# Factorization with the Gram matrix on partitions 0 to 63 and the top block on partitions 64 to 127

## The chip, the cores and the metric

The kernel runs on 1 core of one Trainium2 chip. The metric is the device time of one execution in microseconds. All numbers are float32. Engines: PE is TensorE, DVE is VectorE, ACT is ScalarE, POOL is GpSimd, SP is SyncE.

## What is computed

Two blocks follow each other on x (16 sequences of 128 tokens with 144 channels), both steered by one condition vector for each sequence. First a transformer block with adaptive layer norm (16 heads of 9 channels, MLP of 576), then a rotation inside a 64-dimensional subspace:

```python
# block 1
ada = silu(c) @ W_ada + b_ada            # shift, scale, gate for attention and for the MLP
h = layernorm(x) * (1 + scale_msa) + shift_msa
x = x + gate_msa * attention(h)          # softmax(q k^T / 3) v, then W_proj
h = layernorm(x) * (1 + scale_mlp) + shift_mlp
x = x + gate_mlp * (gelu(h @ W_fc1 + b_fc1) @ W_fc2 + b_fc2)
# block 2
U, _ = qr(P)                             # P is 144 x 64
A = skew(silu(cond) @ W.T + b)           # 64 x 64 for each sequence
R = expm(A)
z = x @ U                                # b t n, n d -> b t d
x = x + (z @ R - z) @ U.T
```

The change concerns only the factorization behind U. It depends on P alone, needs 64 steps one after another, and is spread between the attention work.

## The kernel before

**Stages.** A start (loads, modulations, transposed weights), a loop `attention(b)` for b = 0 to 17 that pipelines the sequences (iteration b scores sequence b, weighs b-1 with its values, closes b-2 and prepares b+1), then the MLP and the rotation for four groups of four sequences. Every engine has a program of its own that is issued in written order. Semaphores are the only links.

**The factorization.** A tile `Z` [128 x 192] holds three blocks of 64 columns: the Gram matrix G = P^T P, an identity that collects the row operations, and the top 64 x 64 block B of P. All of it stands twice, in partitions 0 to 63 and again in 64 to 127. One elimination clears a column below its pivot: row k is spread over all partitions by a matmul with a column of `ident` (result in PSUM bank 7), a column of factors is made from the column of Z, and Z gets the row times the factors added. The step on G (pivot, `rec`, factors `cG`) has no sign rule. The step on B for the same k needs `rec` of G's step (its inverse square root `root`, and `nroot2` = -2 root) and the factors `cG`, so B runs one step behind G.

**Where the steps stand.** Three steps (`FIRST`) stand in the start. The others have slots `STEPS[b, q]`, q = 0 to 3 in each iteration b = 0 to 15 (iterations 4, 9 and 14 have no slot q = 3). In PE's program `step(b, q)` issues `step_rows(k)`: first it waits for the step before, then one matmul for the row of G (L1438, 65 columns) and one for the row of B (L1442, 64 columns at first, 1 at the end). Both use the whole array, 128 x 128, and each makes two records in the trace. The slots' neighbours in PE's program: q = 0 stands between the scores (L1364, tiles of 32 rows) and the weighing with values (L1392, tiles of 32 columns), q = 1 between the transposes of Osb (L1402, whole array) and those of keys and queries (L1333, whole array), q = 2 behind the exponential's products where an iteration has some (L1196, 64 x 64 tiles, two at a time) or behind L1392, and ahead of L1408, q = 3 between the transposed scores (L1376, 32-row tiles) and the projection (L1413, whole array).

In DVE's program `eliminations(k)` (L883 to L914) makes nine operations in that slot: L893 `rec`, L896 `c`, L898 sign, L901 `cG`, L904 pivot, L908 Z of G, L911 `w`, L912 `cB`, L914 Z of B. Around them, in each iteration: two maxima over scores (L967, 1.2 us each, ahead of q = 0 and q = 2), statistics and division (L924, L931, L932, behind q = 1), normalization (L865, behind q = 2), the gate (L920, behind q = 3), and in some iterations parts of the exponential. In POOL's program every slot has three operations: L412 `root`, L413 `nroot2`, L417 `zm` (the masked column of B). PE's transposes `heads_back` (L1402) write the same bank 7 and so also wait until DVE has done the step of slot q = 0.

## Time and profile before

| what | us |
|---|---|
| runs, median | 314.9 |
| runs, lowest to highest | 307.4 to 317.55 (3 runs) |
| span of the profiled execution, first to last instruction | 304.4 |
| busy: PE, DVE, ACT, POOL | 270.9, 211.4, 130.3, 105.1 |
| chain of work that ended last, by engine | PE 73%, DVE 17%, issue 5%, ACT 2% |

The span leaves out what lies ahead of the first instruction and behind the last, so a run's time is longer; the lowest run is 3.0 us above it, the median 10.5 us. In the page a busy engine is not yet one that sets the time. The chain of work that ended last goes back from the last instruction, at each step to what released it; a piece of PE there counts from the end of the instruction before to its own end.

### The profile page before, as it was taken

Reading aid. Unit: us, or ns where it says so; the run is one execution under the profiler, and the core shown is the slowest. Engines: PE = TensorE matmul, PEld = TensorE weight load, DVE = VectorE, ACT = ScalarE, POOL = GpSimd, SP = SyncE. Lnnn points to the kernel's source line nnn. Section 1 sums busy time; section 2 is a strip of 40 time slices with the busy share of each in tenths; the row PEclk is TensorE's granted clock in tenths of the full one; section 3 lists DMA queues with packets and bytes.
Section 4 is the critical chain, followed back from the end, with each engine's and each line's share of the span. In section 5 each row is a group of like instructions: output and inputs, shape, how many; then the busy total and the mean of one; then the engine's idle time right before and its main releaser. Section 6 shows DMA issues by size and latency. Waiting matters only on the chain.

```text
span 304.4 us, 8835 instructions
## 1 busy us (share of the span) xinstructions
PE 270.9 (89%) x3215; PEld 196.3 (64%) x3215; DVE 211.4 (69%) x947; ACT 130.3 (43%) x274; POOL 105.1 (35%) x298
## 2 busy tenths in 40 slices
PE   1897999988999989989997898999888699999994
PEld 1666555666767767677775677777665434775983
DVE  6128876997787988899976776766784466732553
ACT  2114254545545544555544455554543245341221
POOL 7412242543432432455423234322334387300000
PEclk9999799999999999999999999999997989999999
DMA  7938000000000000000000000000000000000013
GB/s 212 252 69 278 37 8 7 11 10 8 3 2 2 3 0 2 2 4 3 2 2 3 0 2 2 3 2 3 2 3 0 2 2 0 4 0 0 2 41 116
DMA packets 9779, 8.44 MB, mean 28 GB/s; under 512 B 2064, under 2 KB 9334, under 8 KB 9608
## 3 DMA queue, kind: packets, MB, share of 16 engines
q1 hardware_dynamic: 9380, 7.11, 8.4%
q10 hardware_dynamic: 356, 0.75, 0.8%
q8 instruction: 27, 0.44, 0.6%
q14 instruction: 16, 0.13, 0.1%
HBM read 6.40 MB, written 1.20 MB: 25 GB/s over the span
## 4 chain that ended last, share of the span: by engine, by line
PE 73%; DVE 17%; issue 5%; ACT 2%; POOL 1%; ACTq 1%; DVEq 0%
PE banks L1438 6%; PE banks L1599 5%; PE banks L1328 5%; PE banks L1364 5%; PE banks L1333 5%; PE banks L1583 4%; PE banks L1329 4%; PE banks L1376 4%; PE banks L1196 4%; PE banks L1442 4%; PE banks L1392 4%; DVE qstk L967 2%; PE banks L1413 2%; PE banks L1402 2%; DVE cB L912 2%
## 5 line engine op out<-in xcount | busy, mean ns | idle before, releaser
L412 POOL TENSOR_TENSOR root<-rec,mhalf 128x1 f32<-128x1 f32 x63 | 34.5, 548 | 133.9 <-DVE Z L908 133.9
L967 DVE TENSOR_REDUCE qstk<-banks 128x8 f32<-128x1024 f32 x32 | 39.0, 1220 | 3.2 <-PE banks L1364 3.0
L551 ACT ACTIVATE E<-banks 128x1024 f32<-128x1024 f32 x32 | 32.8, 1025 | 6.5 <-PE banks L1376 6.1
L1438 PE MATMUL banks<-Z,ident 128*128 128x65 f32 x126 | 25.6, 286 | 7.5 <-DVE Z L914 7.0
L893 DVE RECIPROCAL rec<-banks 128x1 f32<-128x1 f32 x63 | 10.2, 162 | 31.5 <-PE banks L1442 28.2
L1438 PEld LDWEIGHTS banks<-Z,ident 128*128 128x128 f32 x126 | 19.5, 192 | 15.9 <-issue 10.5
L1376 PEld LDWEIGHTS banks<-QM,KT 32*128 32x128 f32 x512 | 17.4, 186 | 14.6 <-issue 14.6
L1376 PE MATMUL banks<-QM,KT 32*128 32x128 f32 x512 | 23.5, 298 | 1.2 <-issue 1.2
L1364 PE MATMUL banks<-KT,QT 32*128 32x128 f32 x512 | 23.2, 295 | 1.0 <-DVE wskT L714 0.9
L1442 PE MATMUL banks<-Z,ident 128*128 128x64 f32 (+62 forms) x126 | 22.9, 262 | 0.4 <-DVE Z L914 0.4
L1392 PE MATMUL banks<-E,V 128*32 128x128 f32 x512 | 21.1, 283 | 1.4 <-DVE tmp L920 0.7
L1364 PEld LDWEIGHTS banks<-KT,QT 32*128 32x128 f32 x512 | 17.3, 185 | 7.1 <-issue 7.1
L1442 PEld LDWEIGHTS banks<-Z,ident 128*128 128x128 f32 x126 | 19.2, 192 | 0.6 <-issue 0.6
L1333 PE MATMUL banks<-ident,qstk 128*128 128x128 f32 x128 | 19.2, 273 | 0.0
L1599 PE MATMUL banks<-wfc2a,gT 128*128 128x144 f32 x128 | 18.6, 288 | 0.0
L1599 PEld LDWEIGHTS banks<-wfc2a,gT 128*128 128x128 f32 x128 | 16.7, 190 | 2.3 <-issue 2.3
L908 DVE SCALAR_TENSOR_TENSOR Z<-banks,cG,Z 128x64 f32<-128x64 f32 x63 | 17.6, 279 | 0.0
L914 DVE SCALAR_TENSOR_TENSOR Z<-banks,cB,Z 128x63 f32<-128x63 f32 (+62 forms) x63 | 15.8, 251 | 2.2
L509 ACT ACTIVATE hT<-banks,mod 128x128 f32<-128x128 f32 (+1 forms) x32 | 12.5, 444 | 11.3 <-PE banks L1315 11.3
L1328 PE MATMUL banks<-wqkv,hT 128*128 128x432 f32 x32 | 16.9, 611 | 0.0
L1583 PE MATMUL banks<-hT1q,wfc1a 128*128 128x512 f32 x32 | 16.7, 620 | 0.0
L901 DVE TENSOR_SCALAR cG<-Z,rec,negmask 128x1 f32<-128x1 f32 x63 | 16.7, 265 | 0.0
(248 smaller groups left out, 606.2 us busy)
## 6 DMA issues: line engine op xcount, KB each, us to landing
gates<-gates_dram SPq DMA_DIRECT2D x1, 2304.0 KB, 9.9
x_all<-in_x_dram SPq DMA_DIRECT2D x4, 288.0 KB, 6.3
out_dram<-x_all SPq DMA_DIRECT2D x8, 144.0 KB, 2.0
wskew<-in_L_cond_W_dram SPq DMA_DIRECT2D x4, 283.5 KB
A<-v SPq DMA_DIRECT2D x63, 4.0 KB
wada<-in_L_cond_W_ada_dram ACTq DMA_DIRECT2D x1, 432.0 KB
wfc1a<-in_L_cond_W_fc_dram SPq DMA_DIRECT2D x1, 288.0 KB
wfc2a<-in_L_cond_W_fc_dram SPq DMA_DIRECT2D x1, 288.0 KB
```

The source lines that it names most:

```text
L412: link(nc.gpsimd.tensor_tensor(root[:, at], rec[:, at], mhalf[:, 0:1], ALU.pow))
L551: nc.scalar.activation(E[:, g, :, :, :].rearrange("p r j t -> p r (j t)"), scored(g), ACT.Exp).then_inc(s_E, 1)
L967: nc.vector.tensor_reduce(qstk[b % 2][:, 8 * g:8 * g + 8, D:D + 1].rearrange("p (j r) a -> p r (j a)", r=4), scored(g).rearrange("p r (j m ...
L1328: mm(bank[4][:, 0:3 * C], hT1[:, :], wqkv1[:, :], start=True, stop=False)
L1333: ins = pe.transpose(dst[:, 128 * j:128 * j + 128], stack[:, 4 * j:4 * j + 4, :].rearrange("p h s -> p (h s)"), ident[:, :])
L1364: ins = mm(bank[r][:, 128 * j:128 * j + 128], QT[rows, 2 * g + j, :], KT[b % 3][rows, 2 * g + j, :], start=True, stop=True)
L1376: ins = mm(bank[r][:, 128 * j:128 * j + 128], KT[b % 3][rows, 2 * g + j, :], QM[rows, 2 * g + j, :], start=True, stop=True)
L1392: ins = mm(bank[6][own, cols], weights[:, first:first + 32], E[:, g, 2 * (i % 2) + p, i // 2, :], start=(p == 0), stop=(p == 1))
L1438: mm(bank[7][:, cols], ident[:, k:k + 1].to_broadcast([128, 128]), Z[:, cols], start=True, stop=True).then_inc(s_Grow, 1)
L1442: mm(bank[7][:, cols], ident[:, k - 1:k].to_broadcast([128, 128]), Z[:, cols], start=True, stop=True).then_inc(s_Brow, 1)
L1583: mm(bank[k][:, :], wfc1a[:, 128 * k:128 * k + 128], hT1q[Q % 2][:, :], start=True, stop=False)
L1599: mm(dst, gT[Q % 2][:, k, cols], wfc2a[:, k, :], start=(k == 0), stop=False)
```

## The change

- Z becomes [128 x 128]. Partitions 0 to 63 hold G and the identity (128 columns), partitions 64 to 127 hold B behind one leading column of ones, that is shifted by one. Nothing stands twice.
- The row of G's step k and the row of B's step k-1 are spread by two matmuls of 64 x 64 tiles, one in each half of the partitions, into the same 65 columns of bank 7, and one set of six DVE operations on all 128 partitions makes both steps. The halves differ by tiles of one number a partition: `flip`, `shift` and `noted` are zero below and hold -2 root, root and -cG in the upper half.
- POOL carries what the upper half needs across: `shift` and `flip` from `rec`, then `noted` from `coef`. So a slot has four POOL operations instead of three, two of them wait inside the DVE step, and `zm` waits for the end of the step. POOL also waits now for the end of each of its own operations where it had run on.
- P is loaded once and not twice (two DMAs fewer), five small memsets are added at the start, and the two reductions behind the scales of U become four.

```diff
-        Z = sb("Z", [128, 3 * RD])
-        rec = sb("rec", [128, RD])
-        root, nroot2 = sb("root", [128, RD]), sb("nroot2", [128, RD])
+        Z = sb("Z", [128, 2 * RD])
+        zm, shift, flip, noted = (sb(n, [128, 1]) for n in ("zm", "shift", "flip", "noted"))
...
-            for p in range(2):
-                sp.dma_start(p1[:, p, :], P[0:C1, :]).then_inc(s_ldP, 16)
-                sp.dma_start(p2[:, p, :], P[C1:C, :]).then_inc(s_ldP, 16)
+            sp.dma_start(p1[:, :], P[0:C1, :]).then_inc(s_ldP, 16)
+            sp.dma_start(p2[:, :], P[C1:C, :]).then_inc(s_ldP, 16)
...
-            def square_root(k):
-
-                wait(pool, s_Gstep, k + 1)
-                at = slice(k, k + 1)
-                link(nc.gpsimd.tensor_tensor(root[:, at], rec[:, at], mhalf[:, 0:1], ALU.pow))
-                nc.gpsimd.tensor_tensor(nroot2[:, at], root[:, at], mtwo[:, :], ALU.mult).then_inc(s_root, 1)
             def masked_column(k):
-                wait(pool, s_Bstep, k)
-                nc.gpsimd.tensor_tensor(zm[:, :], Z[:, k + 2 * RD:k + 2 * RD + 1], negmask[:, k:k + 1],
-                                        ALU.mult).then_inc(s_zm, 1)
+
+                if k > 0:
+                    wait(pool, s_step, k)
+                nc.gpsimd.tensor_tensor(zm[:, :], Z[:, k:k + 1], below[:, k:k + 1], ALU.mult).then_inc(s_zm, 1)
+                pool.wait_ge(s_zm, k + 1)
+
+            def handed_up(k):
+
+                pool.wait_ge(s_rec, k + 1)
+                link(nc.gpsimd.tensor_tensor(shift[upper64, :], rec[lower, :], mhalf[lower, 0:1], ALU.pow))
+                nc.gpsimd.tensor_tensor(flip[upper64, :], shift[upper64, :], mtwo[upper64, :], ALU.mult).then_inc(s_root, 1)
+                pool.wait_ge(s_root, k + 1)
+                pool.wait_ge(s_coef, k + 1)
+                nc.gpsimd.tensor_tensor(noted[upper64, :], coef[lower, :], mone[lower, :], ALU.mult).then_inc(s_noted, 1)
+                pool.wait_ge(s_noted, k + 1)
...
                     if STEPS.get((b, q), RD) < RD - 1:
-                        square_root(STEPS[b, q])
-                        masked_column(STEPS[b, q])
+                        handed_up(STEPS[b, q])
+                        masked_column(STEPS[b, q] + 1)
...
             def eliminations(k):
-                G, B = k < RD - 1, k > 0
-                ...
+                kk, cols = slice(k, k + 1), columns_left(k)
+                pivots = bank[7][:, kk]
+                dve.wait_ge(s_row, k + 1)
+                wait(dve, s_root, k)
+                link(TS(turned[:, :], pivots, 0.0, flip[:, :], ALU.is_ge, ALU.mult))
+                link(STT(apart[:, :], pivots, shift[:, :], turned[:, :], ALU.subtract, ALU.subtract))
+                wait(dve, s_noted, k)
+                dve.wait_ge(s_zm, k + 1)
+                nc.vector.reciprocal(rec[:, :], apart[:, :]).then_inc(s_rec, 1)
+                got_c = lk.mark(STT(c[:, :], pivots, noted[:, :], zm[:, :], ALU.mult, ALU.add))
+                dve.wait_ge(s_rec, k + 1)
+                lk.need(got_c)
+                STT(coef[:, :], c[:, :], rec[:, :], noted[:, :], ALU.mult, ALU.subtract).then_inc(s_coef, 1)
+                dve.wait_ge(s_coef, k + 1)
+                STT(Z[:, cols], bank[7][:, cols], coef[:, :], Z[:, cols], ALU.mult, ALU.add).then_inc(s_step, 1)
...
-                nc.vector.tensor_reduce(usc[:, 0:1], dG[:, :], AX.X, ALU.add).then_inc(s_dred, 1)
-                nc.vector.tensor_reduce(usc[:, 1:2], dB[:, :], AX.X, ALU.add).then_inc(s_dred, 1)
+                for p in range(2):
+                    own = slice(RD * p, RD * p + RD)
+                    nc.vector.tensor_reduce(usc[own, 0:1], dG[:, :], AX.X, ALU.add).then_inc(s_dred, 1)
+                    nc.vector.tensor_reduce(usc[own, 1:2], dB[RD:2 * RD, :], AX.X, ALU.add).then_inc(s_dred, 1)
...
             def step_rows(k):
 
                 rows_read(k)
-                if k < RD - 1:
-                    cols = slice(k, RD + k + 1)
-                    mm(bank[7][:, cols], ident[:, k:k + 1].to_broadcast([128, 128]), Z[:, cols],
-                       start=True, stop=True).then_inc(s_Grow, 1)
-                if k > 0:
-                    cols = slice(2 * RD + k - 1, 3 * RD)
-                    mm(bank[7][:, cols], ident[:, k - 1:k].to_broadcast([128, 128]), Z[:, cols],
-                       start=True, stop=True).then_inc(s_Brow, 1)
+                cols = slice(k, RD + min(k + 1, RD))
+                for own, at in ((slice(0, RD), k), (slice(RD, 2 * RD), max(RD + k - 1, RD))):
+                    ins = mm(bank[7][own, cols], ident[own, at:at + 1].to_broadcast([RD, RD]), Z[own, cols], start=True, stop=True)
+                ins.then_inc(s_row, 1)
```

Here is PE's order in the kernel before, from the scores of an iteration to its keys' transposes, with the slots q = 0 and q = 1:

```order
L1364 MATMUL banks<-KT,QT 128x128 x8
L1438 MATMUL banks<-Z,ident 128x65
L1442 MATMUL banks<-Z,ident 128x39
L1392 MATMUL banks<-E,V 32x128 x8
L1328 MATMUL banks<-wqkv,hT 128x432
L1329 MATMUL banks<-wqkv,hT 128x432
L1376 MATMUL banks<-QM,KT 128x128 x8
L1402 MATMUL banks<-ident,Osb 128x128 x2
L1438 MATMUL banks<-Z,ident 128x65
L1442 MATMUL banks<-Z,ident 128x38
L1333 MATMUL banks<-ident,kstk 128x128 x4
```

The same place on PE in the changed kernel:

```order
L1367 MATMUL banks<-KT,QT 128x128 x8
L1440 MATMUL banks<-Z,ident 64x65 x2
L1395 MATMUL banks<-E,V 32x128 x8
L1331 MATMUL banks<-wqkv,hT 128x432
L1332 MATMUL banks<-wqkv,hT 128x432
L1379 MATMUL banks<-QM,KT 128x128 x8
L1405 MATMUL banks<-ident,Osb 128x128 x2
L1440 MATMUL banks<-Z,ident 64x65 x2
L1336 MATMUL banks<-ident,kstk 128x128 x4
```

Nothing changes its place; two matmuls of the whole array become two on quarter tiles. One step on DVE before, with the semaphores that each operation waits for:

```order
L893 RECIPROCAL rec<-banks 128x1 [waits s_Grow,s_Brow]
L896 SCALAR_TENSOR_TENSOR c<-banks,cG,zm 128x1 [waits s_zm]
L898 TENSOR_SCALAR cB<-banks,nroot 128x1 [waits s_root]
L901 TENSOR_SCALAR cG<-Z,rec,negmask 128x1 [waits o_dve]
L904 SCALAR_TENSOR_TENSOR w<-cB,root,banks 128x1 [waits o_dve]
L908 SCALAR_TENSOR_TENSOR Z<-banks,cG,Z 128x64 [waits o_dve]
L911 RECIPROCAL w<-w 128x1 [waits o_dve]
L912 SCALAR_TENSOR_TENSOR cB<-c,w,cG 128x1 [waits o_dve]
L914 SCALAR_TENSOR_TENSOR Z<-banks,cB,Z 128x42 [waits o_dve]
```

And one step on DVE in the changed kernel:

```order
L905 TENSOR_SCALAR turned<-banks,flip 128x1 [waits s_root,s_row]
L906 SCALAR_TENSOR_TENSOR apart<-banks,shift,turned 128x1 [waits o_dve]
L909 RECIPROCAL rec<-apart 128x1 [waits s_zm,s_noted,o_dve]
L910 SCALAR_TENSOR_TENSOR c<-banks,noted,zm 128x1
L913 SCALAR_TENSOR_TENSOR coef<-c,rec,noted 128x1 [waits o_dve,s_rec]
L915 SCALAR_TENSOR_TENSOR Z<-banks,coef,Z 128x64 [waits s_coef]
```

Three operations are gone, all but `c` depend on the one just ahead, and POOL's results (`s_root`, `s_noted`, `s_zm`) are wanted at the first and the third. POOL's part of one slot in the changed kernel (before it was L412, L413, L417):

```order
L419 TENSOR_TENSOR shift<-rec,mhalf 64x1 [waits s_rec,s_zm]
L420 TENSOR_TENSOR flip<-shift,mtwo 64x1 [waits o_pool]
L423 TENSOR_TENSOR noted<-coef,mone 64x1 [waits s_coef,s_root]
L413 TENSOR_TENSOR zm<-Z,below 128x1 [waits s_step,s_noted]
L429 MEMSET qstk 128x16 [waits s_qmT,s_zm]
```

All four stand in one line behind one another now, and what follows on POOL stands behind `zm`, which waits for the end of the DVE step.

## Rows read from the trace of the kernel before

**Rows 1.** Stretches: start:end, its length, busy of each engine, PEclk, DMA, GB/s.

```profile
56.00:223.00 167.00, 152.89 (x2321) 117.36 (x2320) 134.64 (x607) 83.47 (x178) 60.25 (x186) 1.00 0.01 3
223.00:231.00 8.00, 5.88 (x85) 4.15 (x85) 5.45 (x30) 4.51 (x8) 3.72 (x9) 1.00 0.00 1
231.00:236.00 5.00, 4.45 (x42) 2.98 (x42) 2.41 (x11) 1.92 (x5) 1.06 (x4) 0.66 0.00 0
```

**Rows 2.** The chain in order of time, 196 to 208 us: start, length, what.

```profile
196.93 2.08 PE banks L1196 x64
199.01 0.36 PE banks L1438 x2
...
201.10 0.14 issue
201.23 0.41 PE banks L1438 x2
201.64 0.18 PE banks L1442 x2
201.82 0.35 PE banks L1413 x2
...
203.72 0.36 PE banks L1438 x2
204.08 0.18 PE banks L1442 x2
...
207.51 0.17 PE banks L1438 x2
207.68 0.17 PE banks L1442 x2
```

**Rows 3.** The chain in iteration 9, where no step stands between L1376 and L1413.

```profile
147.08 0.44 PE banks L1413 x2
```

**Rows 4.** The chain: first of the pieces that the sum counts, and the last L912.

```profile
28.89 0.23 DVE cB L912
...
29.58 0.41 PE banks L1438 x2
...
65.83 0.41 PE banks L1438 x2
...
200.61 0.23 DVE cB L912
```

**Rows 5.** DVE and POOL in order of time, 223 to 227 us: start, length, engine, line.

```profile
223.50 0.17 DVE L893 RECIPROCAL rec<-banks 128x1 f32<-128x1 f32 x1
...
224.49 0.55 POOL L412 TENSOR_TENSOR root<-rec,mhalf 128x1 f32<-128x1 f32 x1 [2.81 <-DVE Z L908]
...
224.77 0.22 DVE L914 SCALAR_TENSOR_TENSOR Z<-banks,cB,Z 128x2 f32<-128x2 f32 x1
...
225.12 0.19 POOL L413 TENSOR_TENSOR nroot<-root,mtwo 128x1 f32<-128x1 f32 x1
...
225.69 0.21 DVE L898 TENSOR_SCALAR cB<-banks,nroot 128x1 f32<-128x1 f32 x1
...
225.98 0.21 DVE L904 SCALAR_TENSOR_TENSOR w<-cB,root,banks 128x1 f32<-128x1 f32 x1
...
226.23 0.16 DVE L911 RECIPROCAL w<-w 128x1 f32<-128x1 f32 x1
226.43 0.22 DVE L912 SCALAR_TENSOR_TENSOR cB<-c,w,cG 128x1 f32<-128x1 f32 x1
```

**Rows 6.** In order of time: DVE's step of slot q = 0, then PE's L1402.

```profile
151.54 0.24 DVE L914 SCALAR_TENSOR_TENSOR Z<-banks,cB,Z 128x23 f32<-128x23 f32 x1
...
152.44 0.44 PE L1402 MATMUL banks<-ident,Osb 128*128 128x128 f32 x2
```

**Rows 7.** Groups by line and shape: busy us, mean ns of one, idle before.

```profile
L908 DVE SCALAR_TENSOR_TENSOR Z<-banks,cG,Z 128x64 f32<-128x64 f32 x63 | 17.6, 279 | 0.0
...
L402 POOL TENSOR_TENSOR rstd<-rstd,mhalf 128x4 f32<-128x4 f32 x8 | 8.7, 1085 | 0.7
...
L1196 PE MATMUL banks<-Xm,Ym 64*64 64x64 f32 x128 | 4.6, 220 | 0.9 <-ACT QT L527 0.9
```

More of the change, by code:

```diff
@@ L123, in adaln_block_then_rotation @@
         upper = sb("upper", [128, RD])
-        negmask = sb("negmask", [128, RD])
+        below = sb("below", [128, RD])
         zeros = sb("zeros", [128, 128])
@@ L170, in adaln_block_then_rotation @@
         PT = sb("PT", [RD, C])
-        Z = sb("Z", [128, 3 * RD])
-        rec = sb("rec", [128, RD])
-        root, nroot2 = sb("root", [128, RD]), sb("nroot2", [128, RD])
-        zm = sb("zm", [128, 1])
-        cG = sb("cG", [128, RD])
-        cB, c, w = sb("cB", [128, 1]), sb("c", [128, 1]), sb("w", [128, 1])
-        dG, dB, usc = sb("dG", [128, RD]), sb("dB", [128, RD]), sb("usc", [128, 4])
+        Z = sb("Z", [128, 2 * RD])
+        zm, shift, flip, noted = (sb(n, [128, 1]) for n in ("zm", "shift", "flip", "noted"))
+        turned, apart, rec = sb("turned", [128, 1]), sb("apart", [128, 1]), sb("rec", [128, 1])
+        c, coef = sb("c", [128, 1]), sb("coef", [128, 1])
+        dG, dB, usc = sb("dG", [RD, RD]), sb("dB", [128, RD]), sb("usc", [128, 4])
         v = sb("v", [B, NSK + 1])
@@ L224, in adaln_block_then_rotation @@
                              "s_pr", "s_x1", "s_st1"))
[L225 to L226 removed]
+        s_zm, s_row, s_rec, s_coef, s_step, s_root, s_noted = (
+            sem(n) for n in ("s_zm", "s_row", "s_rec", "s_coef", "s_step", "s_root", "s_noted"))
         s_diag, s_dred, s_usc, s_ETp, s_ET, s_UTp, s_UT, s_Up, s_U, s_Mp, s_M = (
@@ L382, in _ @@
                 diagonal(eye2[own, :], own)
-            for own in (lo, hi):
-                below_diagonal(negmask[own, :], own, -1.0)
+            below_diagonal(below[lo, :], lo, 0)
+            below_diagonal(below[hi, :], hi, -1)
+            make(nc.gpsimd.memset(below[hi, 0:1], 0.0), k_id)
             for own in (lo, hi):
@@ L648, in _ @@
             fill(mtwo[:, :], -2.0)
+            fill(mone[:, :], -1.0)
+            for t in (shift, flip, noted):
+                fill(t[:, :], 0.0)
+            fill(Z[:, :], 0.0)
             fill(v[:, 0:1], 0.0)
@@ L883, in eliminations @@
             def eliminations(k):
-                G, B = k < RD - 1, k > 0
-                if B:
-                    j, jp = bass.ds(k - 1, 1), bass.ds(k - 1 + 2 * RD, 1)
-                    bkk = bank[7][:, jp]
-                    dve.wait_ge(s_Brow, k)
-                if G:
-                    kk = bass.ds(k, 1)
-                    dve.wait_ge(s_Grow, k + 1)
-                    got_rec = lk.mark(nc.vector.reciprocal(rec[:, kk], bank[7][:, kk]))
-                if B:
-                    wait(dve, s_zm, k)
-                    got_c = lk.mark(STT(c[:, :], bkk, cG[:, j], zm[:, :], ALU.mult, ALU.subtract))
-                    wait(dve, s_root, k)
-                    got_sign = lk.mark(TS(cB[:, :], bkk, 0.0, nroot2[:, j], ALU.is_ge, ALU.mult))
@@ L899, in eliminations @@
-                if G:
-                    lk.need(got_rec)
-                    got_cG = lk.mark(TS(cG[:, kk], Z[:, kk], rec[:, kk], negmask[:, kk], ALU.mult, ALU.mult))
-                if B:
-                    lk.need(got_sign)
-                    got_pivot = lk.mark(STT(w[:, :], cB[:, :], root[:, j], bkk, ALU.add, ALU.subtract))
-                if G:
-                    lk.need(got_cG)
-                    cols = columns_left(k)[0]
-                    STT(Z[:, cols], bank[7][:, cols], cG[:, kk], Z[:, cols], ALU.mult, ALU.add).then_inc(s_Gstep, 1)
@@ L909, in eliminations @@
-                if B:
-                    lk.need(got_pivot)
-                    link(nc.vector.reciprocal(w[:, :], w[:, :]))
-                    link(STT(cB[:, :], c[:, :], w[:, :], cG[:, j], ALU.mult, ALU.add))
-                    cols = columns_left(k)[1]
-                    STT(Z[:, cols], bank[7][:, cols], cB[:, :], Z[:, cols], ALU.mult, ALU.add).then_inc(s_Bstep, 1)
+                kk, cols = slice(k, k + 1), columns_left(k)
+                pivots = bank[7][:, kk]
+                dve.wait_ge(s_row, k + 1)
```

67 lines of the change are left out of this document (36 added, 31 removed).

## The prediction

> **What bounds the kernel now.** I read four views, in this order. The stretches first: from 56 to 223 us, where nearly all steps lie, PE is busy 152.9 of 167 us and DVE 134.6 of 167 [rows 1]. Two engines near full can take turns in setting the time, so shares alone decide nothing. The chain of work that ended last, in order of time, shows the turns. In an iteration without heavy DVE work PE is the chain from the row matmuls of slot q = 3 through slot q = 0 to slot q = 1. There DVE takes over for one or two steps, with a maximum between them, and hands back at the row of slot q = 3 after 0.14 us of issue [rows 2]. So a step costs in up to three ways: PE's row matmuls while PE is the chain, the delay from Z to the next row where DVE hands over, and DVE's own operations where DVE is the chain. Of the 63 steps' L912 only 20 stand on the chain, the first at 28.89 and the last at 200.61 us [rows 4]. For single durations I read DVE and POOL in order of time and the groups by shape.
>
> **What a pair of rows costs PE.** Now, in slot q = 0, the chain has 0.36 + 0.18 = 0.54 us for L1438 and L1442 between two tiled neighbours. In slot q = 1, behind a whole-array neighbour, it is 0.17 + 0.17 = 0.34 us. Behind DVE in slot q = 3 it is 0.41 + 0.18, and 0.35 for the first projection matmul after them, 0.94 in all [rows 2]. L1438 is the same work everywhere, so the 0.19 us between 0.36 and 0.17 is the price of going from tiles to the whole array. L1413 pays some of it too: 0.44 where it follows the tiles of L1376 directly [rows 3].
>
> The new pair is two 64 x 64 tiles in opposite corners with 65 columns, in four records. No step has this shape, but the exponential's products do, with 64 columns, in the same two corners and in one bank: 64 records took 2.08 us on the chain, 32.5 ns each [rows 2], each lasting 220 ns [rows 7]. Four records are 0.13 us; with some 0.07 for entering I take 0.20 us. The bounds are 0.13 (nothing for entering) and 0.13 + 0.19 + 0.19 = 0.51 (the 0.19 paid at both ends).
>
> A rule of the Trainium skill speaks against the change: TensorEngine Tiling (Array Packing), section Key Properties, says that a change of tiling mode drains the engine. The step from 0.17 to 0.36 [rows 2] agrees for a change into the whole array. If every change cost that much, slot q = 1 would have two changes where it has none, and would lose.
>
> **The sum, part by part.**
> - Slot q = 0 between tiled neighbours, 12 times on the chain from 65.83 to 203.72 us [rows 2, 4]: 0.54 less 0.20, rounded to 0.35, is 4.2 us. Four earlier rows behind tiled work have another successor that may pay the change instead: 0.2 each, 0.8 us.
> - Rows right behind L1196 with DVE next, five of them, the fourth at 199.01 [rows 2]: again 0.35 each, 1.8 us.
> - Slot q = 1. The row is ready 0.34 less 0.20, so 0.15 us sooner. PE gets nothing from it, since the whole-array transposes behind it now pay the change (0.15 to 0.19). DVE gets it, where it takes over there: seven times, 1.0 us.
> - Rows that DVE hands over to, 14 times from 29.58 to 201.23 [rows 2, 4]. Before 0.94 us to the end of the first projection matmul; after, 0.22 for the first record, 3 x 0.0325 for the others, and 0.44 for L1413 behind tiles [rows 3, 7]: 0.76. So 0.18 each, 2.5 us.
> - DVE's step. Now 1.49 us from the start of L893 (223.50) to the end of L914 (224.77 + 0.22) [rows 5]. The nine operations overlap, as most do not need the one ahead. The six new ones form nearly one line of dependences. The end of the factorization shows such a line by itself: L898 to L904 0.29 us, L904 to L911 0.25, L911 to L912 0.20, L912 0.22 [rows 5]. New: 0.29 + 0.25 to the reciprocal, about 0.36 for it and `c` (the spacing 0.12 of two free operations, then 0.22 and a wait), 0.25 for `coef`, 0.28 for Z [rows 7]: 1.43 us less what the overlap of the first two may give, about 1.40. So three operations less are worth only 0.1 us a step: 20 x 0.1 = 2.0 us. Bounds: 0 and 0.2 each.
> - The five rows in the start: 0.15 each, 0.7 us.
> - At the end of the factorization two more reductions (0.2 us each) stand ahead of what the chain goes through: minus 0.5 us. Memsets and DMAs at the start lie beside loads and the first activation: nothing, and at most 0.4 us if their cover were gone.
>
> Sum: 4.2 + 0.8 + 1.8 + 1.0 + 2.5 + 2.0 + 0.7 - 0.5 = 12.5 us. The profiled span of 304.4 would become 291.9. The median of the runs shown is 10.5 us above that span, and with the same distance it becomes 302.4 us.
>
> **What must stay covered.** Slot q = 0's step has to end before L1402, which writes the same bank. Now Z ends at 151.78 and L1402 starts at 152.44, 0.66 later, of which 0.14 is issue [rows 2, 6]. PE comes 0.35 sooner and DVE ends 0.1 sooner, so about 0.25 us is left. In the iterations with powers of the generator DVE has 0.7 us more behind each step, and there a part of PE's gain will wait for DVE: up to 1 us in all, which I leave in the range.
>
> POOL's line is longer and starts inside the step. From `rec`: 0.08 to its start, 0.63 for the power (224.49 to 225.12 [rows 5]), then three short operations of 0.19 with 0.08 each between: 1.45 us to the end of `zm`. The next step wants it at its reciprocal: 0.36 + 0.25 + 0.28 less 0.16 to the end of Z, 0.14 issue, 0.34 for the row, 0.54 to the reciprocal, some 1.75 us. So 0.3 us is spare for the closest pair, q = 2 to q = 3, and over 1 us elsewhere. That POOL reads the lower half and writes the upper is in no row. I take the same durations; the other bound is that each of the three crossing or following operations takes as much more as L402 (1.09 us, four columns) takes over L412 (0.55) [rows 5, 7].
>
> The clock: after 223 to 231 us, with PE busy 5.9 of 8, the granted clock was 0.66 in the next stretch, while it was 1.00 throughout the loop at 92% busy [rows 1]. With some 20 us of PE's busy time gone the loop is still near 86%. I expect no fall.
>
> **The rivals.**
> 1. *The pair gains little on PE* (chance 0.20). Either the two tiles go one behind the other, four records at 0.09 each (half of L1442's 0.18, [rows 2]) and 0.07 for entering, or the 0.19 is paid twice. Then slot q = 0 gains about 0.1 instead of 0.35, the handover nothing. Left are 12 x 0.1, 5 x 0.1, DVE's 2.0, less 0.5: some 3 to 4 us, 311 us. For it: no mode change from 32-column to 64 x 64 tiles stands by itself in a row. Against it: 32.5 ns a record in L1196. The same page of the Trainium skill, Gotcha 1, says that different row tiles cannot use one PSUM bank at once. By that the pair would be serial; L1196, which fills one bank from two row tiles at 32.5 ns a record [rows 2], does not bear it out.
> 2. *DVE becomes the bound* (0.10). With 0.1 us a step it keeps up only half-way: slots q = 0 (4.2 + 0.8) yield half, others as in the sum, so about 7 to 8 us are left less the power iterations' 1: 308 us.
> 3. *More than the sum* (0.12). Entering costs nothing, the transposes in slot q = 1 pay nothing, DVE's step gets 0.2 shorter: 12.5 + 16 x 0.07 + 6 x 0.15 + 20 x 0.1, and waits of the iteration shrink as well: 17 to 21 us, 296 us.
> 4. *Slower, POOL ends last* (0.06). If crossing the halves doubles POOL's operations or worse, `zm` comes late at the 12 pairs q = 2 to q = 3. The gain of 12.5 is used up at a stall of 1.0 us for each pair, so at a line of 2.8 us instead of 1.45, and over 2% slower needs a stall of 1.6 us, a line of 3.4. With the bound above (three times 0.54 more, 3.1 us) the stall is 1.3 and the time about 318 us, and other pairs would begin to wait as well.
>
> **How the numbers follow.** My forecast, a gain of 8 to 17 us, has 0.52; its own range is 298 to 307. Predicted is 302.4 us. The full range goes from 293 (rival 3) to 312 (rival 1). A measurement tells about 2% here, 6.3 us. Faster by over 2%: the forecast, rival 3, and the better parts of rivals 2 and 1, 0.74. Within 2%: most of rival 1, half of rival 2, 0.20. Slower: 0.06.
>
> **What would show it.** Right: the pair at about 0.20 us on the chain in slot q = 0 with L1392's successor at an unchanged 0.57; L1333 behind slot q = 1 longer by 0.15 to 0.19; 1.35 to 1.45 us from `turned` to the end of Z; no idle time of `rec` or `turned` put down to POOL. Wrong: the pair near 0.4; a wait of L1402 for Z in most iterations; DVE waiting for `zm`, `noted` or `flip`; a granted clock below 1.00 inside the loop.

## The result and the profile after

| | kernel before | changed kernel |
|---|---|---|
| median of four runs | 314.8 us (307.4 to 317.55) | 298.83 us (296.76 to 301.31) |
| profiled execution: span | 304.4 us | 295.0 us |
| mean granted clock of that execution | 0.982 | 0.987 |

The ratio is 0.966, with a 95% interval of 0.954 to 0.977: faster by 3.4%. It is formed from the fast executions of each kernel alone, so it lies nearer to 1 than the quotient of the two medians, 0.949. Between the profiled spans 9.4 us are gained, where the sum said 12.5. The predicted time of 302.4 us lies 3.6 us above the median all the same, because it took the distance of 10.5 us from span to median over from before, and that distance is 3.8 us now.

The profile's page of the changed kernel: busy time, share and instructions of each engine; then the granted clock in 40 slices; then two groups of instructions.

```profile
PE 257.0 (87%) x3219; PEld 176.3 (60%) x3219; DVE 199.3 (68%) x772; ACT 130.0 (44%) x274; POOL 121.5 (41%) x363
...
PEclk9999999999999999999999999999997799999999
...
L905 DVE TENSOR_SCALAR turned<-banks,flip 128x1 f32<-128x1 f32 x64 | 13.6, 212 | 24.8 <-PE banks L1440 24.7
...
L1440 PE MATMUL banks<-Z,ident 64*64 64x65 f32 x256 | 21.0, 239 | 4.9 <-DVE Z L915 4.9
```

L1440 is the new pair, four records a step; L905 is the first of the six operations, and it waits for PE only: POOL stands nowhere as what ended its idle time in that row. The stretches that answer to [rows 1]:

```profile
55.00:213.00 158.00, 141.85 (x2320) 102.51 (x2320) 123.25 (x452) 83.75 (x178) 73.08 (x236) 1.00 0.02 4
213.00:221.00 8.00, 5.45 (x83) 3.78 (x83) 4.96 (x27) 4.14 (x8) 3.53 (x10) 1.00 0.00 0
221.00:226.00 5.00, 4.10 (x41) 2.89 (x42) 2.67 (x12) 1.45 (x3) 1.52 (x4) 0.66 0.00 0
```

The loop is 9 us shorter (158 for 167), and both engines lost somewhat more than that: PE 11.0 us, DVE 11.4. PE's share is 90% where it was 92%; the prediction had put some 20 us less of PE and 86%. The chain in order of time for the iteration of [rows 2]:

```profile
189.68 0.12 PE banks L1440 x4
189.80 0.62 issue
190.41 0.30 PE banks L1411
...
191.48 0.26 PE banks L1440 x4
191.74 0.44 PE banks L1416 x2
...
193.74 0.26 PE banks L1440 x4
194.00 0.57 PE banks L1395 x16
...
197.25 0.26 PE banks L1440 x4
197.51 1.02 PE banks L1336 x8
```

The same instructions behind the rows of slots q = 0 and q = 1 in the chain of before:

```profile
204.26 0.57 PE banks L1392 x16
...
207.85 0.93 PE banks L1333 x8
```

Four things are to be seen. In slot q = 0 (193.74) the pair takes 0.26 us where the rows took 0.54, and L1395 behind it an unchanged 0.57. In slot q = 1 (197.25) it takes 0.26 instead of 0.34, but the eight transposes behind it 1.02 where they took 0.93. Right behind the exponential's products (189.68), which are 64 x 64 tiles themselves, it takes only 0.12; yet PE then stands for 0.62 us (what it waits for is shown in the last part). And the row of slot q = 3 no longer comes through DVE here: PE itself is the chain from the products to the projection, 2.06 us (189.68 to 191.74) against 2.81 before (199.01 to 201.82, [rows 2]).

Where DVE still hands over, the chain and DVE in order of time show:

```profile
152.79 0.33 PE banks L1440 x4
153.12 0.44 PE banks L1416 x2
```

```profile
151.22 0.21 DVE L905 TENSOR_SCALAR turned<-banks,flip 128x1 f32<-128x1 f32 x1
...
152.36 0.28 DVE L915 SCALAR_TENSOR_TENSOR Z<-banks,coef,Z 128x64 f32<-128x64 f32 x1
```

The handover is 0.77 us (0.76 in the prediction); DVE's step is 1.42 us (151.22 to 152.64) where [rows 5] gave 1.49.

POOL's line ends last at two places. DVE and POOL in order of time at the second of them:

```profile
133.84 0.68 DVE L796 SCALAR_TENSOR_TENSOR evenL<-N,evenL 128x512 f32<-128x512 f32 x1
```

```profile
133.93 0.64 POOL L420 TENSOR_TENSOR flip<-shift,mtwo 64x1 f32<-64x1 f32 x1
...
135.16 0.12 POOL L429 MEMSET qstk<- 128x16 f32 x1
```

`flip` takes 0.19 us elsewhere. Here it lasts as long as DVE's 512-column operation on two tensors, and behind it stand `noted`, `zm` and the clearing of a key column (L429), for which PE's transposes (L1336, 135.43) wait. The Trainium skill, page SBUF — State Buffer, section "SBUF: two separate sides", says that DVE with two operands in SBUF and POOL reading SBUF lock each other out for a whole instruction; the 0.64 against 0.19 us agrees, and so do four powers of the run pool_extra below, 0.99 to 1.05 instead of 0.54 us.

The end of the steps, DVE in order of time, of before and of the changed kernel. The heads' transpose waits for `ON` (PE, 231.30 in before and 221.81 now):

```profile
226.82 0.30 DVE L920 TENSOR_TENSOR tmp<-banks,gates 128x144 f32<-128x144 f32 x1
```

```profile
216.28 0.30 DVE L921 TENSOR_TENSOR tmp<-banks,gates 128x144 f32<-128x144 f32 x1
...
219.88 0.21 DVE L951 TENSOR_REDUCE usc<-dG 64x1 f32<-64x64 f32 x1 [0.93 <-POOL dB L442]
...
220.61 0.22 DVE L952 TENSOR_REDUCE usc<-dB 64x1 f32<-64x64 f32 x1
...
221.36 0.31 DVE L933 TENSOR_TENSOR ON<-banks,rsum 128x144 f32<-128x144 f32 x1
```

From `tmp` to that transpose are 5.53 us; before they were 4.48 (226.82 to 231.30). The start of `tmp` shows a gain of 10.54 us (226.82 to 216.28), and this place gives 1.05 back.

### The profile page after: what moved, and what is told of

Its sections match the earlier page's. It is cut to its first block, busy times and chain, and to the rows that moved or that the text cites. A ratio compares the mean times of both kernels' runs of the same rounds, so it can differ in the third digit from the quotient of the medians.

```text
span 295.0 us, 9036 instructions
## 1 busy us (share of the span) xinstructions
PE 257.0 (87%) x3219; PEld 176.3 (60%) x3219; DVE 199.3 (68%) x772; ACT 130.0 (44%) x274; POOL 121.5 (41%) x363
## 4 chain that ended last, share of the span: by engine, by line
PE 66%; DVE 18%; issue 9%; POOL 2%; ACT 1%; ACTq 1%; DVEq 1%; POOLq 0%
PE banks L1597 6%; PE banks L1336 5%; PE banks L1367 5%; PE banks L1379 4%; PE banks L1581 4%; PE banks L1331 4%; PE banks L1440 4%; PE banks L1199 4%; PE banks L1395 4%; PE banks L1332 3%; DVE qstk L970 3%; PE banks L1416 2%; DVE apart L906 2%; DVE coef L913 2%; PE banks L1405 2%
## 5 line engine op out<-in xcount | busy, mean ns | idle before, releaser
L419 POOL TENSOR_TENSOR shift<-rec,mhalf 64x1 f32<-64x1 f32 x63 | 34.1, 542 | 93.6 <-DVE rec L909 93.3
L905 DVE TENSOR_SCALAR turned<-banks,flip 128x1 f32<-128x1 f32 x64 | 13.6, 212 | 24.8 <-PE banks L1440 24.7
L1440 PE MATMUL banks<-Z,ident 64*64 64x65 f32 x256 | 21.0, 239 | 4.9 <-DVE Z L915 4.9
L1395 PE MATMUL banks<-E,V 128*32 128x128 f32 x512 | 21.0, 283 | 1.4 <-DVE tmp L921 0.7
L1440 PEld LDWEIGHTS banks<-Z,ident 64*64 64x64 f32 x256 | 12.9, 132 | 15.6 <-issue 9.5
L1336 PE MATMUL banks<-ident,qstk 128*128 128x128 f32 x128 | 19.4, 274 | 0.4 <-POOL qstk L429 0.4
L915 DVE SCALAR_TENSOR_TENSOR Z<-banks,coef,Z 128x64 f32<-128x64 f32 x64 | 18.2, 284 | 2.3
L913 DVE SCALAR_TENSOR_TENSOR coef<-c,rec,noted 128x1 f32<-128x1 f32 x64 | 14.1, 220 | 6.7
L520 ACT ACTIVATE hT<-banks,mod 128x128 f32<-128x128 f32 (+1 forms) x32 | 12.5, 444 | 11.4 <-PE banks L1318 11.4
L420 POOL TENSOR_TENSOR flip<-shift,mtwo 64x1 f32<-64x1 f32 x63 | 14.3, 227 | 5.0
L554 ACT ACTIVATE qstk<-banks 128x144 f32<-128x144 f32 x16 | 4.9, 306 | 25.5 <-PE banks L1332 25.5
L423 POOL TENSOR_TENSOR noted<-coef,mone 64x1 f32<-64x1 f32 x63 | 13.7, 217 | 4.9
```

Source lines behind the costliest of these rows:

```text
L419: link(nc.gpsimd.tensor_tensor(shift[upper64, :], rec[lower, :], mhalf[lower, 0:1], ALU.pow))
L913: STT(coef[:, :], c[:, :], rec[:, :], noted[:, :], ALU.mult, ALU.subtract).then_inc(s_coef, 1)
L1336: ins = pe.transpose(dst[:, 128 * j:128 * j + 128], stack[:, 4 * j:4 * j + 4, :].rearrange("p h s -> p (h s)"), ident[:, :])
L1395: ins = mm(bank[6][own, cols], weights[:, first:first + 32], E[:, g, 2 * (i % 2) + p, i // 2, :], start=(p == 0), stop=(p == 1))
L1440: ins = mm(bank[7][own, cols], ident[own, at:at + 1].to_broadcast([RD, RD]), Z[own, cols], start=True, stop=True)
```

## The experiments

The theory after the result: PE and DVE take turns, so what a step costs is partly PE's rows and partly DVE's operations, and a microsecond on either is worth only a part of itself. The rivals: DVE alone sets the loop; or POOL's longer line does; or the quarter tiles as such are the whole gain.

**pair_twice**: every pair of rows is issued twice.

```
+                for again in range(2):
-                for own, at in (...):
-                    ins = mm(...)
+                    for own, at in (...):
+                        ins = mm(...)
```

> The changed kernel with every pair of row matmuls issued twice into the same columns (the second overwrites the first with the same values), so eight records a step instead of four. If PE's row time is what the change saved and still costs, four more records at 0.0325 us are added wherever PE or the handover from DVE stands on the chain, some 45 of the 63 steps: about 5 to 6 us slower than the changed kernel's 298.8, so near 304. If the nine to six DVE operations carried the gain and PE's rows lie beside other work, nothing is added: 299.

303.51 us (303.15 to 305.04), ratio 0.983 (0.970 to 0.995), 4.7 us above the changed kernel. The four further records add 0.12 us in most slots, 7.7 us over the 64 steps, and the last step comes 4.4 us later. Behind the products the doubled pair takes 0.23 and the idle time after it shrinks from 0.62 to 0.50: there the row is free. So about six tenths of what a row costs PE reach the end.

**whole_row**: one product over the whole array for both halves in all steps but the first, with a selecting operand of which each step's 128 columns lie 64 numbers apart (ScalarE writes it at the start, in two activations and 7.2 us, into space that is used only later).

```
+                    mm(bank[7][:, cols], picks[:, k:8192:RD], Z[:, cols], ...)
```

> The changed kernel with one matmul of the whole array for both halves, instead of two on quarter tiles, in all steps but the first. Its stationary operand is a table of selected columns that ACT writes in its idle time at the start (7 us, meant to be hidden between 4 and 14 us). If half the number of matmuls is what saves PE time, whatever their tile, the time stays within 1.5 us of the changed kernel: slots q = 0 and q = 2 lose 0.1 to 0.24 us each (0.36 against 0.26 and 0.12), slot q = 1 gains 0.2 (0.17 against 0.26, and no change of mode ahead of the transposes). If the quarter tiles are what saves, the rows cost as much as one row did before plus the mode changes, and most of the gain is lost: 307 or more.

309.71 us (307.32 to 314.26), ratio 1.001 (0.995 to 1.008): all of the gain gone. By this alone the tiles would be the gain. But the line of the product in its trace shows weight loads that no other row needs (ns, min/median/max):

```profile
L1449 PEld LDWEIGHTS banks<-Z,picks x126: 291/310/338, 25.3 to 229.2; 128*128 128x128 f32 x126
```

310 ns, against 188 for the repeated column of the kernel before and 132 for a tile's. The experiment changed two things, and the next set it right.

**whole_flat** and **whole_flat_again**: the same, with each step's 128 numbers side by side.

```
-                    mm(bank[7][:, cols], picks[:, k:8192:RD], Z[:, cols], ...)
+                    mm(bank[7][:, cols], picks[:, 128 * k:128 * (k + 1)], Z[:, cols], ...)
```

> The changed kernel with one product over the whole array in place of the four quarter-tile ones, as in the run before this one, but its selecting operand now lies contiguous (128 consecutive numbers a partition) instead of with a stride of 64 numbers. In the run before this one a weight load of that product took 310 ns at the median against 188 for the repeated column of the kernel before and 132 for a tile's, and a row 0.38 to 0.62 us on the chain of waits against 0.26 for the pair, so the 11 us that it lost may belong to the stride. Theory (the stride was the cost, the quarter tiles save only a little): weight loads of 0.19 us, a row of 0.36 on the chain, 0.1 above the pair, given back in part by transposes of 0.92 instead of 1.03 behind it; over 64 steps 2 to 5 us, so 301 to 304 us. Rival (a whole-array row costs 0.17 us a step whatever its operand's layout): 308 us or more.

302.93 us (300.65 to 303.02), ratio 0.970 (0.959 to 0.981).

> The changed kernel with one whole-array product per row of which the selecting operand is contiguous, again, beside the changed kernel itself. In its first trace the steps stand within 0.3 us of the changed kernel's up to 61 us, and all of the 4.9 us by which it ends later falls into two stretches at half clock (61 to 64 us and 105 to 115 us). Theory (tiles and a contiguous whole-array row cost the same, the clock made the difference): within 2 us of the changed kernel. Rival (the whole array takes the clock down more often, so the tiles pay through the clock): again about 4 us above the changed kernel, with a mean granted clock of 0.95 to 0.965 in most runs where the changed kernel has 0.97 or more.

299.39 us (298.21 to 303.14), ratio 0.958 (0.952 to 0.963), beside 0.958 (0.953 to 0.963) for the changed kernel in the same rounds. In this kernel the tiles bring nothing over a contiguous whole-array row. The second trace's chain, for the iteration shown above:

```profile
189.39 0.37 PE banks L1449 x2
189.76 0.37 issue
190.13 0.30 PE banks L1419
...
191.33 0.41 PE banks L1449 x2
191.73 0.30 PE banks L1424 x2
...
193.59 0.37 PE banks L1449 x2
...
197.20 0.17 PE banks L1449 x2
197.37 0.88 PE banks L1344 x8
```

Behind the products row and idle time are 0.74 us in both kernels (0.37 + 0.37, 0.12 + 0.62). In slot q = 0 the whole-array row costs 0.11 more, at the handover 0.71 against 0.77 us, and in slot q = 1 the row with its transposes 1.05 against 1.28 us. So the price of a change of tiling stands on the instruction behind the change: with the whole-array row it is on the row in slot q = 0 (0.37 instead of 0.17) and gone from the transposes and the projection (0.88 and 0.30); with tiles it is on the pair and on these (1.02 and 0.44). L1395, 0.57 us behind either, shows nothing of it.

**before_tiles**: the kernel before with both of its rows as tiles, its nine operations and POOL's line untouched.

```
-                    mm(bank[7][:, cols], ident[:, k:k + 1].to_broadcast([128, 128]), Z[:, cols],
-                       start=True, stop=True).then_inc(s_Grow, 1)
+                    for p in range(2):
+                        own, at = slice(RD * p, RD * p + RD), RD * p + k
+                        ins = mm(bank[7][own, cols], ident[own, at:at + 1].to_broadcast([RD, RD]), Z[own, cols],
+                                 start=True, stop=True)
+                    ins.then_inc(s_Grow, 1)
```

> The kernel before, with each of its two whole-array rows of a step replaced by two products of 64x64, one for each half of Z (both halves still alike, VectorE's nine operations and GpSimd's line unchanged): the quarter tiles alone. A step's rows would take 0.26 + 0.13 = 0.39 us on the chain of waits against 0.36 + 0.18 = 0.54, and transposes behind them 1.03 against 0.92. Theory (engines take turns, and both the rows and the shorter chain on VectorE pay): 0.05 to 0.15 us for each of about 50 steps that lie on the chain, 2 to 6 us, so 308 to 311 us where the kernel before has 313. Rival (all of the gain is the tiles'): 302 us or less. Rival (the tiles bring nothing, the halved number of rows and operations does): 313 us.

306.29 us (303.7 to 308.77), ratio 0.986 (0.975 to 0.997). Its chain in slots q = 0 and q = 1:

```profile
202.13 0.26 PE banks L1440 x4
202.40 0.07 PE banks L1447 x4
...
205.71 0.26 PE banks L1440 x4
205.97 0.07 PE banks L1447 x4
206.04 1.03 PE banks L1333 x8
```

0.33 instead of 0.54 in slot q = 0; with transposes, 1.36 instead of 1.27 in slot q = 1. The tiles alone gain 1.4%, the single row with six operations 4.2% without any tile, both together no more than that 4.2%. The row times suggest why: they are two ways to much the same saving on PE, not two savings.

**dve_extra**: one more operation in each step's line of dependences on VectorE.

```
+                link(TS(turned[:, :], turned[:, :], 1.0, None, ALU.mult))
```

> The changed kernel with one more DVE operation on 128 x 1 in each step, a multiplication by one in the line between turned and apart, 0.25 us. The chain of the changed kernel holds some 23 of the 63 steps on DVE. By the theory of engines that take turns it costs 0.25 us at those and at a few more that come over: 6 to 8 us, 305 to 307. If DVE is the bound of the whole loop: 15 us, 314. If PE alone is: under 1 us.

312.98 us (309.85 to 314.79), ratio 1.013 (1.007 to 1.019), 14 us above the changed kernel. In DVE's order of time it costs 0.18 us (the next operation starts that much later):

```profile
66.20 0.15 DVE L906 TENSOR_SCALAR turned<-turned 128x1 f32<-128x1 f32 x1
66.38 0.22 DVE L907 SCALAR_TENSOR_TENSOR apart<-banks,shift,turned 128x1 f32<-128x1 f32 x1
```

By the median alone this is where the expectation put a rival: 314 us if DVE bounds the whole loop. But 64 times 0.18 is 11.5 us, so 14 cannot all be this operation. The table below takes it apart.

**pool_extra**: the square root computed twice in POOL's line, 0.62 us a step.

```
+                link(nc.gpsimd.tensor_tensor(spare[upper64, :], rec[lower, :], mhalf[lower, 0:1], ALU.pow))
```

> The changed kernel with one more power on POOL ahead of shift in each step, 0.62 us more in POOL's line. By my estimate of 0.3 us spare at the closest pair of steps (q = 2 to q = 3) and over 1 us elsewhere it costs 0.3 us at some 12 places, and the memset behind POOL's line (L429) comes late for the transposes of slot q = 1 in more iterations than now, up to 0.5 us each: 4 to 9 us slower than the changed kernel, 303 to 308. If POOL's line is already what ends last in most steps: over 20 us, 320 or more. If it had plenty of room: 299.

311.76 us (308.78 to 313.98), ratio 1.006 (0.999 to 1.013), 13 us above. In its list of waits:

```profile
DVE turned L907 <- POOL flip L422: 13.8, 19, 1.7
```

19 steps wait for POOL, ten in slot q = 3 and nine in slot q = 1, where the estimate had only the dozen pairs q = 2 to q = 3. The median lies above the expected 303 to 308. The added power is not always 0.62 us either: at 127, 134, 140 and 151 us the power behind it runs beside a 512-column operation of DVE on two tensors and takes 0.99 to 1.05 us.

**after_again**: the changed kernel once more.

> The changed kernel as it is, on the same chip and in the same rounds as the next two. The traces so far differ by stretches of a few us in which TensorE's granted clock is half, at places that change from run to run; outside them the 64 steps of two kernels with the same order come at the same distances to 0.1 us. Expected: a median of 298 to 301 us, whose scatter goes with the mean granted clock (0.987 to 0.989 gives 297 to 299, 0.97 gives 299 to 301).

300.56 us (298.56 to 303.76), ratio 0.958 (0.953 to 0.963). Its trace beside the first one is what makes the others readable. I compared the start of `coef` in each of the 64 steps. Up to the first step the traces agree; at the second after_again is 2.1 us late; then the distance stays at 2.1, to 0.1 us, up to the thirtieth; it goes to 3.6 in one step at 107 us; and stays to the last. The second jump is this stretch, of the first trace and then of this one:

```profile
105.00:112.00 7.00, 6.94 (x84) 4.90 (x84) 5.91 (x23) 3.97 (x10) 3.70 (x13) 1.00 0.01 4
```

```profile
105.00:112.00 7.00, 5.94 (x69) 4.62 (x70) 4.66 (x20) 2.76 (x7) 2.70 (x9) 0.76 0.01 4
```

Half clock (0.5, the 1.2 GHz level) from 107.5 to 111 us, with PE busy all the time ahead of it, takes 1.5 us. The first jump is in the products' durations at 22 to 25 us, where the view's granted clock reads 1.00 in both; PE in order of time, of the first trace and of this one:

```profile
23.03 0.27 PE L1158 MATMUL banks<-ident,wskew 126*128 126x126 f32 x1
```

```profile
24.22 0.42 PE L1158 MATMUL banks<-ident,wskew 126*128 126x126 f32 x1
```

The same instruction takes 0.42 instead of 0.27 us. Within the first trace, too, one transpose changes like that:

```profile
13.66 0.42 PE L1318 MATMUL banks<-ident,xn 128*16 128x128 f32 x1
...
24.20 0.27 PE L1318 MATMUL banks<-ident,xn 128*16 128x128 f32 x1
```

So PE works at the slow durations at first in both traces (this transpose takes 0.42 us at 13.66 in after_again as well). In the first the products shorten at 21 us, in this one only at 25.5, and the 1.00 of the view does not show it. Both differences belong to the execution, not to the kernel. Taken out of each trace where it has them ("last step": how much later `coef` of the last step starts than in the changed kernel's first trace):

| trace | last step | second step late | half clock within the steps | what is left |
|---|---|---|---|---|
| before | 10.6 | -0.4 | 1.4 at 30 to 33 us | 9.6 |
| pair_twice | 4.4 | 0 | none | 4.4 |
| whole_row | 14.8 | 1.7 | 6.2 in three | 6.9 |
| whole_flat | 4.9 | -0.4 | 5.5 in two | -0.2 |
| whole_flat_again | -0.3 | 0.1 | none | -0.4 |
| dve_extra | 12.9 | 2.2 | 3.6 in three | 7.1 |
| pool_extra | 11.0 | 0 | 1.6 in one | 9.4 |

What a half-clock stretch costs is estimated from the jump of the distances at its place, about 1.5 us for one of 3.4 us, so what is left is good to about 1 us. So dve_extra costs some 7 us by itself, six tenths of 11.5, inside what turn-taking had set. pool_extra is 9.4, a little above its bracket. The rest of their 14 and 13 us stands in the later start (2.2 us in dve_extra) and in half-clock stretches, within the steps and behind them (234 to 251 us in dve_extra, 222 to 226 and 232 to 236 in the changed kernel). Whether the edits bring these on is open: dve_extra ran at 0.939 to 0.955 in all its runs, the changed kernel at 0.960 to 0.989 in its own, and the kernel before at 0.945 to 0.988. By the same count before_tiles, laid over the trace of the kernel before, is 1.8 us ahead at the last step, and 5.1 without its two stretches at half clock.

**scales_later**: the four reductions of the diagonals moved behind the heads' scaling on VectorE.

```
             def transposed_E():
                 ...
-                dve.wait_ge(s_diag, 2)
-                for p in range(2): ...   (four reductions)
             def scaled_UT():
+                dve.wait_ge(s_diag, 2)
+                for p in range(2): ...
```

> The changed kernel with the four reductions of the diagonals on VectorE put behind the statistics, 1/rowsum and the scaling of the heads' output, ahead of the scaling of UT, instead of behind the copies of E transposed. In the changed kernel's trace they wait 0.93 us for the diagonal on GpSimd's line (0.23 + 1.05 us of rstd stand ahead of it there) and take 0.95 us, and 0.31 + 0.17 + 0.32 us of VectorE, then the heads' transpose at 221.81 us, stand behind them on the chain. Theory: the chain loses that wait and the reductions at this place, 1.5 to 2 us, and the scaling of UT, no longer ahead of the heads, comes no later than it is needed: 297 us where the changed kernel has 298.8. Rival: E transposed or the scaling of UT is the next to end last, gain under 0.5 us.

297.69 us (295.98 to 300.6), ratio 0.950 (0.938 to 0.962). In its trace the steps keep the changed kernel's distances (3.4 us late, 1.9 in the start and 1.5 at 107 us), and from `tmp` to L1471, the first user of the scaled UT, are 6.7 us (219.72 to 226.44) instead of 8.1. But now PE idles for UTr there, 1.04 us, and UT on DVE for POOL's scales, 1.50 us: heads no longer wait, UT does. The rival held in part.

**both**: that, and the key column cleared ahead of the step's operations in POOL's line.

```
+                    if q == 0 and within(b, 1, B - 2):
+                        column_cleared(b - 1)
                     if STEPS.get((b, q), RD) < RD - 1:
                         handed_up(STEPS[b, q])
```

> The same move of the reductions, and in GpSimd's line the clearing of the key column (0.12 us) ahead of a step's four operations instead of behind them. In the changed kernel's trace the transposes of PE waited for it twice, 0.4 us in all, at 43.96 us and 135.2 us. Theory: 0.3 us less than with the first move alone, 296.7 us; the two waits are gone and GpSimd's step comes 0.12 us later in 14 iterations, which shows only where its line ends last. Rival: the line ends last in most of these 14, and the whole is 1 to 1.5 us slower than with the first move alone.

301.44 us (294.78 to 302.92), no verdict: its four runs had clocks from 0.954 to 0.988. In its trace POOL no longer stands on the chain near 42 us, and the lag behind the changed kernel drops by 0.3 us at the 11th step and by 0.3 at the 41st and 42nd. Two places, as expected; the median of 301.44 against the expected 296.7 can't show it.

**diagonals_first**: the clearing as in both; POOL's diagonal products ahead of the last 1/sqrt; the reductions ahead of the copies of E transposed.

```
+                    if q == 1 and b == B:
+                        diagonals()
                     if q == 1 and b in (8, 12, 16):
                         inverse_roots(b - 8, b - 4, s_var2, b // 4 - 1, s_rstd2)
```

> The changed kernel with three moves: the clearing of the key column ahead of a step's operations in GpSimd's line; the two products with the mask of the diagonal ahead of the last 1/sqrt of the norms (0.23 + 1.05 us) in that line, so that they end about 218.0 us instead of 219.85 us of the changed kernel's trace; and the four reductions ahead of the copies of E transposed, in VectorE's idle 1.05 us ahead of these. Theory: 0.6 us from the clearing (that is what the run with both moves showed at two places, steps 10 and 41), and at the end the heads' transpose comes 1.6 us earlier and the scaling of UT as well, with neither ending last alone: 2 us less than the changed kernel on the same chip, 296.5 to 298 us, a ratio of 0.945 to 0.955 to the kernel before. Rival: GpSimd's 1/sqrt then delays the scaling's own, the scaling of UT ends last as in the run before this one, gain 0.6 to 1 us.

296.34 us (293.01 to 302.18), ratio 0.944 (0.938 to 0.950), 4.2 us below the changed kernel in the same rounds and 5.6% below the kernel before: the best version here. Its DVE in order of time:

```profile
216.36 0.30 DVE L926 TENSOR_TENSOR tmp<-banks,gates 128x144 f32<-128x144 f32 x1
...
218.11 0.21 DVE L952 TENSOR_REDUCE usc<-dG 64x1 f32<-64x64 f32 x1 [0.48 <-POOL dB L442]
...
219.97 0.31 DVE L938 TENSOR_TENSOR ON<-banks,rsum 128x144 f32<-128x144 f32 x1
```

`ON` starts 3.61 us behind `tmp` where it was 5.08, and the chain there goes through the exponentials of ACT and the scores on PE instead of DVE's line. That explains 1.5 us, and the clearing 0.6. The other 2 us of the medians are within what the clock does to them (0.957 to 0.992 here, 0.960 to 0.971 beside it).

## Why the prediction came out as it did

**The mechanism.** That the chain takes turns, and that the change pays on PE, on DVE and at the handover, held: pair_twice and dve_extra each cost about six tenths of what they add (dve_extra once the clock's part is taken out). The time lay in the range, on its faster side. Only 9.4 of the 12.5 us came; the steps themselves gained 10.54 us by the start of `tmp`, where the sum (without its minus 0.5) had 13.0. By its terms:

- **The pair.** The step that failed is "with some 0.07 for entering I take 0.20 us". Entering costs 0.13 (four records of 0.0325 in 0.26 us), behind 32-row tiles and behind the whole array alike, and nothing behind 64 x 64 tiles (0.12). Slot q = 0 gains 0.28, not 0.35: 0.8 us less over twelve places. The Trainium skill, page TensorEngine Tiling (Array Packing), section Key Properties, says that a change of tiling mode drains the engine; the 0.26 against 0.12 us agrees.
- **Slot q = 1.** PE gains nothing there, as said. The transposes pay 0.09 to 0.10, not 0.15 to 0.19, and the row is ready 0.08 sooner, not 0.15.
- **Behind the products.** Here "again 0.35 each" failed, and with it the count of five: in the chain of before four rows behind L1196 have DVE next (120.77, 185.62, 199.01, 222.92), and behind two more (145.27, 212.38) PE went on by itself. There the pair is shorter by 0.43, but rows and idle time took 0.75 and 0.73 us, and now take 0.12 + 0.62 = 0.74. Pair_twice (0.23 + 0.50) and whole_flat_again (0.37 + 0.37) show the same sum, so it is not PE's row that ends last. The chain calls the wait "issue", but the order of time and the program name it:

```profile
189.72 0.60 ACT L509 ACTIVATE Xm<-banks 128x512 f32<-128x512 f32 x1 [2.26 <-PE banks L1199]
...
190.41 0.30 PE L1411 MATMUL banks<-ident,ON 128*128 128x128 f32 x1 [0.62 <-issue]
```

  ACT copies the products out of bank 5, which L1411 writes next, and the program has PE wait for that copy (`bank5_read`). The copy starts 0.04 us behind the products and takes 0.60; L1411 starts 0.10 behind its end, here as in before (212.42, 213.12). Together that is the 0.74. So where PE goes on by itself behind the products, up to 0.74 us of its rows are free. The iteration gained 0.92 us nevertheless (q = 0 to q = 0, 13.38 to 12.46), because DVE, which was the chain there from 199.6 to 201.1 us, left it.
- **The handover.** 0.77 us for the 0.76 predicted. The chain of before has 13 handovers rather than 14, and behind three of them (29.58, 41.74, 54.26) no projection follows.
- **DVE's step.** 1.42 to 1.43 for "about 1.40". The gain is 0.06 to 0.07 a step and not 0.1: some 0.7 us over twenty steps.
- **The start.** The gain until 64 us is 2.86 us (66.45 against 63.59), of which up to 1.4 is the half clock that the trace of before had at 30 to 33 us. The two traces were not alike there, and no row of one trace can tell.
- **The end.** The reductions' term was the most wrong: minus 0.5 predicted, 1.05 measured. I counted 0.2 us for each of two more. What was missed is that they wait 0.93 us for the diagonal in POOL's line, whose two products start only behind the last 1/sqrt.
- **POOL's line.** Its length was right (1.45 us predicted from the end of `rec` to the end of `zm`; 39.60 to 41.08 in the changed kernel are 1.48), and no `turned` waits for it. Nor did the shared bank bind more than before: the waits of L1405 for Z, weight loads included, are 1.7 us where those of L1402 were 1.5. What the prediction left out is who else stands in that line: the clearing of the key column now comes behind four operations that begin late in the step, and PE's transposes waited for it at 44 and at 135 us, 0.3 us each by the run both. And the line had less room than the prediction's "over 1 us elsewhere": with 0.62 us more 19 steps waited.
- **The clock.** No fall within the loop in the trace of the changed kernel, as expected, but falls of 1.5 us occur in other executions of it. The predicted median took over a distance between span and median that was mostly this: among executions of the kernel before, the one of 307.31 us had a mean clock of 0.988, those of 314.9 and 317.6 had 0.945 and 0.946.

**The rivals.** *The pair gains little*: no; 0.28 of 0.35. Its mechanism, the price paid at both ends, exists at a smaller size (0.13 in, 0.10 out). *DVE becomes the bound*: no; doubling the pair would then have cost nothing. *More than the sum*: no. *POOL ends last*: not with a line of 1.48 us. But the point from which it decides was put too far: at "a line of 2.8 us" the gain was to be used up, and with 0.62 us more, a line of 2.1, pool_extra lost 9.4 of the 9.6 us.

**What stays open.** Of the 9.6 us between the kernels PE's shorter rows bring about 5 alone, by before_tiles. For the rest the halved number of rows and the shorter step act together; dve_extra's slope (six tenths) on 0.065 us by 64 steps gives an estimate of 2.5 us for the step. The remaining 2 us are assigned to nothing. The two were not run apart. Nor was it tried what brings the clock down.

## What to carry to other kernels

Before building a packed form, price the plain one with a good layout: a whole-array product with contiguous selecting columns did here what four quarter tiles do. Price a change of tiling on the instruction behind it as well, and a moved operation by everything that stands behind it in its engine's line. And lay two traces over each other step by step before reading a difference: a jump of 1.5 us or more within one step was the clock's here, a steady slope the kernel's.

## What was not expected of the hardware

- A stationary operand read with a stride of 64 numbers loads in 310 ns, contiguous in 189, and one repeated column in 188; over 63 steps the stride cost about 7 us (6.9 left for whole_row, -0.2 and -0.4 for the contiguous ones).
- The price of a change of tiling depends on the direction: 0.13 us into 64 x 64 tiles from 32-row tiles and from the whole array; for whole-array transposes behind them 0.10 against the kernel before and 0.14 against whole_flat_again (1.02, 0.88); 0.19 for a whole-array row behind 32-row tiles [rows 2].
- Outside a few stretches, two executions of one kernel keep the distances of 64 steps to 0.1 us; a stretch at half clock of 3.5 us takes about 1.5 us, and the moment in the start from which PE's products are short (21 or 25.5 us) another 2.
